# All loops of all engines written out, and the expert numbers loaded one pair at a time

### What is the reference?

```python
x = x + L0_xattn(layernorm(x), ctx)      # single-head attention, cross attention, FFN
x = x + L0_ffn(layernorm(x))             # 16-head causal attention, then experts
x = x + L1_xattn(layernorm(x), ctx, ctx, mask)
x = x + L1_ffn(layernorm(x))             # ternary weights, 8-bit activations
...
topw, topi = jax.lax.top_k(rp, 2)
gates = jnp.sum(jax.nn.one_hot(topi, 8) * topw[..., None], axis=1)
hmid = jax.nn.gelu(jnp.einsum('th,ehf->tef', hn2, w1), approximate=False)   # w1: 8 x 128 x 256
y = jnp.einsum('tef,efh->th', hmid * gates[:, :, None], w2)                 # w2: 8 x 256 x 128
```

### What was edited?

Every hardware loop (`Fori`) on SyncE, GpSimd, ScalarE, VectorE and TensorE becomes a Python loop, so that each iteration is emitted as code of its own and every wait compares with a constant. There are 20 such loops, for example

```diff
-            with pe.Fori(0, NG - 4) as i:
+            for i in range(0, NG - 4):
                 b_pass(i + 2, 3)
```

```diff
@@ -1569,9 +1569,9 @@
             mm(pe, banks[:, 5, 0:3 * XT], ones[:, :], spread[:, :, :].rearrange("p a b -> p (a b)")).then_inc(R["counted"], 1)
             pe.wait_ge(R["row_index"], 2)
 
-            def experts(first, count):
-
-                _, of = nc.values_load_multi_w_load_instructions(expert_i[0:1, bass.ds(first * 2, count * 2)], engines=[mybir.EngineType.PE], min_val=0, max_val=NE - 1)
+            def experts(n):
+
+                _, of = nc.values_load_multi_w_load_instructions(expert_i[0:1, 2 * n:2 * n + 2], engines=[mybir.EngineType.PE], min_val=0, max_val=NE - 1)
                 return of
 
             def x_tokens(n, par, slot, filled):
@@ -1608,32 +1608,29 @@
                         last = mm(pe, banks[:, 6 + par, t * D:(t + 1) * D], hrT[:, par, t, f, :], e_w2[:, bass.ds(of[t], 1), f, :].rearrange("p a d -> p (a d)"), start=f == 0, stop=f == EB - 1)
                 last.then_inc(E["d"], 1)
 
-            def x_step(k, at, filled, of, first):
-
-                if 3 <= at < PAIRS + 3:
-                    x_down(k - 3, (at + 1) % 2, of[2 * (at - 3 - first):])
-                if at < PAIRS:
-                    x_tokens(k, at % 2, at % GBUF, filled * 32)
-                if 2 <= at < PAIRS + 2:
-                    x_hidden_T(k - 2, at % 2)
-                if 1 <= at < PAIRS + 1:
-                    x_up(k - 1, (at + 1) % 2, of[2 * (at - 1 - first):])
-
-            of = experts(0, 7)
+            of = {}
+
+            def x_step(k):
+
+                if 3 <= k:
+                    x_down(k - 3, (k + 1) % 2, of.pop(k - 3))
+                if k < PAIRS:
+                    of[k] = experts(k)
+                    x_tokens(k, k % 2, k % GBUF, (k // GBUF + 1) * 32)
+                if 2 <= k < PAIRS + 2:
+                    x_hidden_T(k - 2, k % 2)
+                if 1 <= k < PAIRS + 1:
+                    x_up(k - 1, (k + 1) % 2, of[k - 1])
+
             for k in range(8):
-                x_step(k, k, k // GBUF + 1, of, 0)
+                x_step(k)
                 if k == 6:
                     pe.wait_ge(R["yp_in"], 48)
                     pe.wait_ge(E["y"], 4)
                     pe.transpose(banks[:, 7, 2 * D:2 * D + 2 * TILES], yp_rows[:, :], ident[0:2 * TILES, 0:2 * TILES]).then_inc(R["yp_T"], 1)
             pe.wait_ge(R["yp"], 1)
-            with pe.Fori(0, (PAIRS - 8) // 4) as i:
-                of = experts(i * 4 + 5, 6)
-                for c in range(4):
-                    x_step(i * 4 + (8 + c), 8 + c, i + 3, of, 5)
-            of = experts(PAIRS - 3, 3)
-            for k in range(PAIRS, PAIRS + 3):
-                x_step(k, k, 0, of, PAIRS - 3)
+            for k in range(8, PAIRS + 3):
+                x_step(k)
             pe.wait_ge(E["y"], PAIRS)
 
             pe.wait_ge(W["sum"], 1)
```

More of the change, by code:

```diff
@@ L323, in _ @@
                 sp.dma_start(dst, src).then_inc(W["c_in"], 16)
-            with sp.Fori(0, rounds - 1) as i:
+            for i in range(0, rounds - 1):
                 sp.wait_ge(A["ctx_T"], (i + 1) * NS)
@@ L336, in _ @@
             x2_view = x2_dram.rearrange("(s r j) d -> r s j d", s=SEQ, r=2)
-            with sp.Fori(0, NG) as i:
+            for i in range(0, NG):
                 sp.wait_ge(B["res"], i + 1)
@@ L356, in _ @@
             y_tiles = y_dram.rearrange("(t p) d -> p t d", p=P)
-            with sp.Fori(0, PAIRS // 2) as i:
+            for i in range(0, PAIRS // 2):
                 for par in range(2):
@@ L366, in _ @@
             c_context_in(1)
-            with sp.Fori(0, NG - 2) as i:
+            for i in range(0, NG - 2):
                 sp.wait_ge(C["ctx_T"], i + 2)
@@ L452, in _ @@
                 pool_rstd(gp, L0, s, small_first(s))
-            with gp.Fori(0, NG // NS - 1) as i:
+            for i in range(0, NG // NS - 1):
                 for s in range(NS):
                     pool_rstd(gp, L0, (i + 1) * NS + s, small_first((i + 1) * NS + s))
-            with gp.Fori(0, NG // NS) as i:
+            for i in range(0, NG // NS):
                 def rstd_of(place):
@@ L535, in _ @@
             b_pass(1, 1)
-            with gp.Fori(0, NG - 4) as i:
+            for i in range(0, NG - 4):
                 b_pass(i + 2, 3)
@@ L638, in _ @@
         def _(act):
-            with act.Fori(0, NG // NS) as i:
+            for i in range(0, NG // NS):
                 def apply(place, tile, out):
@@ L736, in _ @@
             b_pass(1, 1)
-            with act.Fori(0, NG - 4) as i:
+            for i in range(0, NG - 4):
                 b_pass(i + 2, 3)
@@ L749, in _ @@
                 act.activation(hr[:, n, :, :], banks[:, 2 + n, :].rearrange("p (t f) -> p t f", t=2), ACT.Gelu).then_inc(E["hr"], 1)
-            with act.Fori(0, (PAIRS - 2) // 2) as i:
+            for i in range(0, (PAIRS - 2) // 2):
                 for par in range(2):
@@ L814, in _ @@
             c_pass(0, 0)
-            with act.Fori(0, NG - 2) as i:
+            for i in range(0, NG - 2):
                 c_pass(i + 1, 1)
@@ L888, in _ @@
             dve.wait_ge(A["x_moved"], 16)
-            with dve.Fori(0, NG // NS - 1) as i:
+            for i in range(0, NG // NS - 1):
                 for s in range(NS):
                     first_stats((i + 1) * NS + s)
-            with dve.Fori(0, NG // NS) as i:
+            for i in range(0, NG // NS):
                 def statistics(place, tile):
@@ L1052, in _ @@
             b_pass(1, 1)
-            with dve.Fori(0, NG - 4) as i:
+            for i in range(0, NG - 4):
                 b_pass(i + 2, 3)
@@ L1133, in _ @@
             dve.tensor_copy(yp_i[:, :], banks[:, 7, 2 * D:2 * D + 2 * TILES]).then_inc(R["yp"], 1)
-            with dve.Fori(0, (PAIRS - 8) // 4) as i:
+            for i in range(0, (PAIRS - 8) // 4):
                 for c in range(4):
@@ L1262, in _ @@
             c_pass(0, 0)
-            with dve.Fori(0, NG - 2) as i:
+            for i in range(0, NG - 2):
                 c_pass(i + 1, 1)
@@ L1351, in _ @@
             pe.wait_ge(W["masks"], SELECTS)
-            with pe.Fori(0, NG // NS) as i:
+            for i in range(0, NG // NS):
                 def transposes(s, bank, tiles):
@@ L1769, in _ @@
             c_pass(0, 0)
-            with pe.Fori(0, NG - 2) as i:
+            for i in range(0, NG - 2):
                 c_pass(i + 1, 1)
```

### What does the profiler show before the change?

How to read it: one execution, slowest core, us unless ns; L and a number is a source line. 1 busy time by engine, 2 the same in 40 slices (tenths; PEclk the granted TensorE clock), 3 DMA queues, 4 the chain that set the end, 5 groups by cost and what they waited for, 6 DMA issues and landing times.

```text
span 1195.6 us, 17215 instructions
## 1 busy us (share of the span) xinstructions
PE 846.3 (71%) x5354; PEld 610.7 (51%) x5363; DVE 638.7 (53%) x1902; ACT 469.7 (39%) x872; POOL 400.5 (34%) x479
## 2 busy tenths in 40 slices
PE   4879687928888798882375767128877778877752
PEld 3654365416655666662265656115645555555441
DVE  5561456145665656663432333204767666767665
ACT  5655665534434554432011101023534435355232
POOL 5240124021143334333653531534425415321100
PEclk9979797967887877885588878658968778688775
DMA  9000100040000000001122211411111111010000
GB/s 296 5 1 1 35 0 0 0 106 1 9 29 16 18 20 27 28 28 36 46 70 53 68 48 45 106 22 23 14 27 18 26 26 18 22 14 17 9 1 18
DMA packets 44696, 40.23 MB, mean 34 GB/s; under 512 B 5424, under 2 KB 37232, under 8 KB 44528
## 3 DMA queue, kind: packets, MB, share of 16 engines
q1 hardware_dynamic: 31088, 26.34, 7.7%
q0 software_dynamic: 13568, 13.40, 5.8%
HBM read 24.35 MB, written 15.37 MB: 33 GB/s over the span
## 4 chain that ended last, share of the span: by engine, by line
PE 36%; issue 24%; DVE 21%; POOL 12%; ACT 4%; DMA 2%; DVEq 0%; POOLq 0%; another core or an unknown queue 0%; ACTq 0%; SPq 0%
PE banks L1270 29%; POOL xs_scratch L508 4%; DVE mx L851 3%; PE banks L1317 3%; DVE arena L853 2%; POOL small_a L399 2%; POOL x_all L575 2%; ACT arena L609 1%; PE banks L1599 1%; DVE arena L843 1%; POOL arena L463 1%; DVE arena L864 1%; DVE am L1182 1%; PE banks L1345 1%; DVE stats L825 1%
## 5 line engine op out<-in xcount | busy, mean ns | idle before, releaser
L1270 PE MATMUL banks<-arena 128*128 128x128 f32 (+1 forms) x2304 | 279.2, 393 | 9.7 <-DVE arena L864 6.7
L1270 PEld LDWEIGHTS banks<-arena 128*128 128x128 f32 (+1 forms) x2304 | 215.9, 196 | 66.8 <-issue 42.2
L1270 PE MATMUL banks<-arena,w_t 128*128 128x512 f32 x272 | 141.5, 637 | 7.5 <-ACT arena L666 2.5
L631 ACT ACTIVATE arena<-banks 128x512 f32<-128x512 f32 x128 | 70.3, 601 | 156.4 <-PE banks L1317 156.4
L1270 PE MATMUL banks<-e_w,arena 128*128 x432 | 91.0, 359 | 47.6 <-issue 45.2
L575 POOL DMA_INDIRECT x_all<-y_scratch,yp_i x64 | 100.1, 1564 | 61.7 <-DMA x_all<-x_scratch 32.1
L1317 PE MATMUL banks<-ident,arena 128*128 128x128 f32 x512 | 83.3, 320 | 40.8 <-DVE arena L853 40.8
L1270 PEld LDWEIGHTS banks<-e_w,arena 128*128 128x128 f32 x432 | 73.0, 228 | 62.0 <-issue 58.1
L851 DVE TENSOR_REDUCE mx<-banks 128x16 f32<-128x1024 f32 x64 | 78.1, 1220 | 39.3 <-PE banks L1270 38.2
L1270 PE MATMUL banks<-w_t,arena 128*128 128x128 f32 x512 | 81.4, 311 | 23.4 <-DVE arena L843 13.5
L1317 PEld LDWEIGHTS banks<-ident,arena 128*128 128x128 f32 x512 | 69.9, 166 | 49.2 <-DVE arena L853 46.0
(11 more groups left out here) (229 smaller groups left out, 1343.9 us busy)
## 6 DMA issues: line engine op xcount, KB each, us to landing
y_scratch<-arena SPq DMA_DIRECT2D x36, 128.0 KB, 2.1
x_scratch<-arena SPq DMA_DIRECT2D x8, 256.0 KB, 2.3
x_scratch<-arena SPq DMA_DIRECT2D x16, 128.0 KB, 2.2
arena<-in_ctx SPq DMA_DIRECT2D x8, 256.0 KB, 2.9
out<-arena SPq DMA_DIRECT2D x8, 256.0 KB, 2.3
x_all<-x_scratch SPq DMA_DIRECT2D x2, 896.0 KB, 9.2
arena<-xs_scratch,row_i POOLq DMA_INDIRECT x72, 2.6
e_w<-in_L_ffn_w SPq DMA_DIRECT2D x1, 1024.0 KB, 8.1
```

What stands on the lines that cost most here:

```text
L631: act.activation(pr_T[:, k % 2, g, :, :, :], banks[:, 2 * (k % 2) + g, :].rearrange("p (r u k) -> p r u k", r=2, u=2), ACT.Exp).then_inc(H ...
L1270: return pe.matmul(dst, lhsT, rhs, start=start, stop=stop, skip_group_check=True)
```

### How long did it take before?

| | |
|---|---|
| median of 3 runs | 1204.33 us |
| profiled execution, own time | 1197.33 us |
| span of that execution | 1195.6 us |
| instructions | 17215 |
| mean granted TensorE clock | 0.793 of full speed |
| busy: TensorE matmul, VectorE, ScalarE, GpSimd | 71%, 53%, 39%, 34% of the span |
| chain that ended last | TensorE 36%, issue 24%, VectorE 21%, GpSimd 12% |
| queues that bring instructions | 40 packets, 0.50 MB |

### What happened to the run time?

New time over old: 0.9659, so faster.

The changed kernel takes 1165.61 us (median of 4 runs, 1161.72 to 1172.04) beside 1207.13 us for the kernel before (4 runs, 1201.97 to 1213.52): a ratio of 0.9659, 95% interval 0.9588 to 0.9729. It is 3.4% faster.

The account below looks back on a forecast made before the run. TensorE was taken to set the pace in the expert stage: 43 + 10 us removed, 20 added, stated as 31 net; with 2 us for other loops, 1204 - 33 = 1171 us, range 1152 to 1194.

Parts of the forecast that it names:

- 31 us gained in the expert stage: Expert stage, TensorE: net gain of about 31 us from removing gaps and slow restarts, less the added loads.
- 2 elsewhere: All loops outside the expert stage: 2 us gained, little because register waits and loop turns are hidden there.
- 53 us removed: Expert stage, TensorE: 43 us of gaps and 10 us of slow restarts removed by the change.
- 20 added: Expert stage: 72 added loads cost 27 us if nothing hides them, of which 20 us remain.
- The stage's gain reached the end: Expert to final stage: all of the gain reaches the end, since the final stage starts from the last expert output.
- seven gaps of 5.83 us: Heads of TensorE's expert loop iterations: idle 5.83 us each, loading 12 expert numbers and turning the loop; all removed.
- one of 2.24: Behind TensorE's expert loop: the group of six loads costs 2.24 us, removed by the change.
- 10 us of slow restarts: Expert stage: matmuls running slower just after a gap, estimated at 1.5 us each, 10 us in all.
- a quarter of the new loads: Loads behind the down projection's matmuls: perhaps a quarter covered by work already queued, 27 us becoming 20.
- The price of a load: TensorE's expert stage: about 0.37 us a load, taken from the six loads behind the loop.
- The way to end slower: Expert stage: each of 36 steps pays a fixed 2.24 us per load group, 81 us, time 1232; slower 0.05.

### Why was the prediction right, and where its terms missed?

**The main cause.** The changed kernel loads each expert number once, two in a step, and uses them a step or more later. Before, TensorE loaded twelve at the head of every four steps, four of them for the second time, and used the first at once. Putting only this back into the kernel with all loops written out made it 1188.5 us, with an expert stage of 156.2 us in place of 125.3; making only this change in the kernel with its other 19 loops gave 1169.0 us beside 1209.9, with an expert stage of 126.1. So of the 34.9 us by which this stage is shorter, 30.9 are the loads and 4.0 the written-out loops. Kernels that differ from row to row give the account for four steps, each from one trace:

| what changes | four steps, us |
|---|---|
| kernel before: loop, 12 numbers at the head | 18.72 |
| all loops written out, the same 12 numbers | 18.23 |
| 12 numbers, none used right behind the load (one run) | 15.71 |
| 8 numbers, each loaded once | 12.68 |
| two in each step (the changed kernel) | 14.02 |

The loops gave 0.5 us, the use right behind the load 2.5 (why it costs this is not shown), the four needless numbers 3.0 (1.4 in the gap, the rest matmuls that no longer run slowly behind it), and spreading the loads took 1.3 back. 4.7 us in seven iterations are 33 of the 34.9 us.

In the time of the whole kernel the shares depend on the order. Written-out loops with the old loads gave 21 us by the medians (1188.5 beside 1209.9, ratio 0.9846, 0.9779 to 0.9913) and 9 by the traces; the new loads gave 23 us on top, 25 by the traces. In the other order, the new loads with the other 19 loops in place gave 41 us, 29 by the traces, and writing these out 3 us on top (1169.0 to 1165.6, with overlapping ranges), 5 by the traces. The loads are the larger part in either order; the exact share stays open. The medians show more than the traces since the traced execution of the kernel before was its shortest, 1197.3 us; what made the others longer is not shown.

**Place: right; the sum: close, with a slip.** 1171 us was predicted, with 31 us gained in the expert stage and 2 elsewhere; it is 1165.6 us, with 34.9 us in the expert stage and nothing to be seen elsewhere in the two traces. The prediction's own terms, 53 us removed and 20 added, leave 33 us and not 31, so they come to 1169 us. The 2 us for the other loops are neither confirmed nor refuted: by the medians the loops gave between 3 and 21 us, by the order in which the two parts of the change are made. The stage's gain reached the end, as forecast: the last stage took 442.4 us before and 443.1 after.

**Removed: too little.** The prediction took away seven gaps of 5.83 us, one of 2.24 and 10 us of slow restarts, 53 us. Without what the new loads add (33 steps of 0.75 us) the stage would now last 100.5 us, so 60 us were removed. The first gap alone was 7.6 us long, and the loss behind the gaps was larger than 1.5 us each: an iteration of 18.72 us less four steps of 2.73 and a gap of 5.9 leaves 1.9. (The prediction read 19.2 us for an iteration. They alternate between 19.2 and 18.3 us, and it took a long one.)

**Added: too little.** The prediction let queued work cover a quarter of the new loads, 27 us down to 20. That quarter was not there: a step grew from 2.73 to 3.48 us, by 0.75 us, twice the 0.37 us. 33 steps make 25 us; only the first three lay under the wait for the gathered tokens. 7 us too little removed and 5 us too little added nearly cancel, and so the forecast is nearer than its terms, which is luck.

**The price of a load: the number right by luck, the mechanism wrong.** 0.37 us for each load, got from the group of six loads behind the loop (2.24 us), happened to fit two numbers in a step. But it is not the load: without the range checks the changed kernel's step fell to 2.88 us and its time to 1149.5 us, so 0.60 of the 0.75 us were the four checks. Nor does the price hold for other groups: twelve numbers cost 5.5 us where the first are used at once, 3.2 us where none is, eight 1.8 us. The sixteen checks of eight numbers would be 2.3 us at 0.145 us each, an estimate from the gaps of twelve with and without checks; so in a group once in four steps some of the work seems to run beside queued matmuls, though no run isolates it.

**The loop turn.** By the prediction's price of 0.37 us a load, 12 loads are 4.4 us, which leaves 1.4 us of the gap of 5.83 us for the loop turn. Without the loop 5.5 us were left, seven gaps of 40.3 us in all in place of 43.0, so the turn was about 0.4 us. The Trainium skill, Runtime: NRT & Kernel Launch, section "Instruction fetch mechanics", says that a taken branch whose target lies outside the two pages of code at hand stalls until that page is fetched, and names this as one reason to write loops out. In this loop the trace shows no more than those 0.4 us.

**The way to end slower.** It was that a group costs a fixed latency, 2.24 us in each of 36 steps. A step with its own group grew by 0.75 us, so there is no such floor.

### What carries over to other kernels?

Idle time with no releaser at the head of a loop is a list of instructions to read, not yet a loop turn: here 3.5 of 5.9 us were range checks on loaded numbers and 0.4 the turn. Load each address number once, some steps ahead of its use; several together cost less here than the same number in twos (1.8 us for eight, 3.0 us for four times two, and 1157.9 us for the kernel in place of 1165.6). Price a change of such loads from a run with the same count and the same distance to the first use, since a price per number did not carry over.

### What did the runs show of the hardware?

- A range check of a register on TensorE's queue took 0.14 to 0.15 us, where nothing covered it, and matmuls waited behind it. One load of two numbers without checks added 0.15 us to a step. The Trainium skill, DMA: Bandwidth & Descriptors, section "Latency and other measured facts", gives a floor of about 600 ns for a `tensor_load`; 0.15 us is below it, and how much of a load ran beside queued matmuls no run here separates.
- The clock followed the gaps. With gaps of 5.5 us it was 0.84 in the expert stage, of 3.2 us 0.89, of 1.8 us 0.96, and with 0.56 us in each step 0.99. Behind a gap of 5.39 us, in the kernel with all loops written out and twelve numbers at the head of every four steps, two transposes took 0.64 us in place of 0.38. Two windows of that kernel, right behind a gap and some 5 us later, in the columns of the windows above:

```profile
706.50:708.80 2.30, 2.23 (x10) 2.23 (x11) 0.00 (x0) 0.00 (x0) 0.00 (x0) 0.50 0.00 0
...
712.00:716.00 4.00, 3.92 (x28) 3.23 (x26) 2.63 (x7) 0.60 (x1) 2.27 (x4) 1.00 0.41 107
```

  The granted clock was 0.50, the lower of the engine's two levels (1.2 GHz), behind 5.39 us of idling, and 1.00 (2.4 GHz) after some us of back-to-back matmuls.
- A part of what the expert stage gains seems to be given back. In the five traced kernels with all loops written out the expert stage took 156, 136, 125, 118 and 106 us, and the last stage, with the same work, 438, 438, 443, 444 and 449 us, at clocks of 0.75, 0.75, 0.74, 0.75 and 0.73. But the three kernels that keep their loops outside the expert stage do not order so well: 160, 126 and 122 us there, 442, 442 and 448 us in the last stage. It is one trace each, and no run isolated it.
